# Expert weights in idle attention stacks, and tables of place in 128 columns

## What was changed

In the first mixture `stackQ` becomes 128 partitions high, and a view of it (`stack_w`) holds the weights of four groups. Groups 0 to 2 go to the ring as before, groups 3 to 6 to the stack once the last scores of the first segment have been made, and groups 7 to 15 to the ring again, each when the group before it in its place is done. The constant rows of `stackQ` are overwritten by weights, so VectorE sets them again for each buffer, during experts 16, 18 and 20, and the loads of the second segment's first three steps wait for that. In the second mixture the place (1 to 256) becomes a place in 1 to 128 and two flags that say in which half it lies; the table compares with 128 numbers, and the values are multiplied by each flag and stand side by side, 10 columns in place of 5.

```diff
--- before.py
+++ after.py
...
 WRING = 3
+WSTACK = 4
...
-        stackQ = sb("stackQ", [ALL_ROWS, 3, NH, S], BF16)
+        stackQ = sb("stackQ", [P, 3, NH, S], BF16)
...
         wd_b = sb("wd_b", [P, WRING, GRP, 2, D])
+        stack_w = stackQ[:, :, :, :].rearrange("p b h t -> p (b h t)").bitcast(F32)\
+            .rearrange("p (g w e n) -> p g w e n", g=WSTACK, w=3, e=GRP)
...
-        slot_of = arena[:, 0:NT * K1].bitcast(BF16).rearrange("p (n t s) -> p n t s", n=2, t=NT)
+        slot_of = arena[:, 0:NT * P].bitcast(BF16).rearrange("p (n t s) -> p n t s", n=2, t=NT)
...
         x_slots = slot_tiles
+        half_vals = xT_all[:, 2 * K1:2 * K1 + NT * E1 * SB * NVAL // 2].bitcast(BF16)\
+            .rearrange("p (e t c v) -> p e t c v", e=E1, t=NT, c=SB)
...
         we_loaded = [s_(f"we_loaded{j}") for j in range(WRING)]
+        ws_loaded = s_("ws_loaded")
...
             "y_gated", "y_high", "y_left", "y_mid", "y_split", "token_of_ready", "added", "final_ready"))
+        def ring_of(g):
+            return g % WRING if g < WRING else (g - WRING - WSTACK) % WRING
+        def loads_of(g):
+            return 1 if g < WRING else 2 + (g - WRING - WSTACK) // WRING
+        def in_stack(g):
+            return WRING <= g < WRING + WSTACK
+        def weights_of(g):
+            if in_stack(g):
+                wg, wu, wd = (stack_w[:, g - WRING, w, :, :] for w in range(3))
+                return wg, wu, wd.rearrange("p e (h d) -> p e h d", h=2)
+            r = ring_of(g)
+            return wg_b[:, r, :, :], wu_b[:, r, :, :], wd_b[:, r, :, :, :]
...
-                if g >= WRING:
-                    sp.wait_ge(e_down, GRP * (g - WRING + 1))
-                r, e = g % WRING, slice(GRP * g, GRP * (g + 1))
-                sp.dma_start(wg_b[:, r, :, :], a["L0_ffn_wg"][e].rearrange("e d h -> d e h")).then_inc(we_loaded[r], 16)
-                sp.dma_start(wu_b[:, r, :, :], a["L0_ffn_wu"][e].rearrange("e d h -> d e h")).then_inc(we_loaded[r], 16)
-                sp.dma_start(wd_b[:, r, :, :, :], a["L0_ffn_wd"][e].rearrange("e (h p) d -> p e h d", p=P))\
-                    .then_inc(we_loaded[r], 16)
+                if g == WRING:
+                    sp.wait_ge(e_full, 16 * SEGMENTS[0][1])
+                elif g >= WRING + WSTACK:
+                    before = g - WRING - WSTACK if g < 2 * WRING + WSTACK else g - WRING
+                    sp.wait_ge(e_down, GRP * (before + 1))
+                e, loaded = slice(GRP * g, GRP * (g + 1)), ws_loaded if in_stack(g) else we_loaded[ring_of(g)]
+                wg, wu, wd = weights_of(g)
+                sp.dma_start(wg, a["L0_ffn_wg"][e].rearrange("e d h -> d e h")).then_inc(loaded, 16)
+                sp.dma_start(wu, a["L0_ffn_wu"][e].rearrange("e d h -> d e h")).then_inc(loaded, 16)
+                sp.dma_start(wd, a["L0_ffn_wd"][e].rearrange("e (h p) d -> p e h d", p=P)).then_inc(loaded, 16)
             def first_mixture():
-                for g in range(WRING):
+                for g in range(WRING + WSTACK):
...
                                  y_rows[:, e % 2, :, :]).then_inc(y_stored[e % 2], 16)
-                    if e % GRP == GRP - 1 and e // GRP + WRING < NGRP:
-                        load_experts(e // GRP + WRING)
+                    g = e // GRP
+                    if e % GRP == GRP - 1 and not in_stack(g):
+                        after = g + WRING + WSTACK if g < WRING else g + WRING
+                        if after < NGRP:
+                            load_experts(after)
...
                     sp.wait_ge(e_full, 16 * (n - 2))
-                else:
+                if SEGMENTS[1][0] <= n < SEGMENTS[1][0] + 3:
+                    sp.wait_ge(q_rows_ready, n - SEGMENTS[1][0] + 4)
+                if n < 3:
...
                     dst = psE[:, at % 3, i * S + q0:(i + 1) * S]
-                    mm = pe.matmul(dst, stackK[:, buf, h, kb * P:(kb + 1) * P], stackQ[:, buf, h, q0:S],
+                    mm = pe.matmul(dst, stackK[:, buf, h, kb * P:(kb + 1) * P], stackQ[0:ALL_ROWS, buf, h, q0:S],
...
                     if e < E0:
-                        r, j, g, m = e // GRP % WRING, e % GRP, e // CAST, e % CAST
+                        j, g, m = e % GRP, e // CAST, e % CAST
+                        wg, wu, _ = weights_of(e // GRP)
                         if j == 0:
-                            pe.wait_ge(we_loaded[r], 48 * (e // GRP // WRING + 1))
+                            if in_stack(e // GRP):
+                                pe.wait_ge(ws_loaded, 48 * WSTACK)
+                            else:
+                                pe.wait_ge(we_loaded[ring_of(e // GRP)], 48 * loads_of(e // GRP))
...
                         rows = slotT[g % 2].rearrange("p (j e a) -> p e j a", e=CAST, a=ROWS)[:, m, :, :]
-                        for w, at in ((wg_b, 0), (wu_b, 512)):
+                        for w, at in ((wg, 0), (wu, 512)):
...
                                                .rearrange("p (j a) -> p j a", a=ROWS),
-                                               w[:, r, j, h * P:(h + 1) * P], rows, start=True, stop=True)
+                                               w[:, j, h * P:(h + 1) * P], rows, start=True, stop=True)
...
                         d = e - 1
-                        r, j = d // GRP % WRING, d % GRP
+                        _, _, wd = weights_of(d // GRP)
...
                                 mm = pe.matmul(psM[0:HC, d % 2, c * P:(c + 1) * P],
-                                               hT[:, d % 2, h, c * HC:(c + 1) * HC], wd_b[:, r, j, h, :],
+                                               hT[:, d % 2, h, c * HC:(c + 1) * HC], wd[:, d % GRP, h, :],
...
                         pe.wait_ge(xs_ready, e - 1)
-                    for c in range(SB):
-                        for t in range(NT):
-                            mm = pe.matmul(psA[:, c * NVAL:(c + 1) * NVAL], slot_of[:, e % 2, t, c * P:(c + 1) * P],
-                                           vals[:, e, t, :], start=t == 0, stop=t == NT - 1)
+                    for t in range(NT):
+                        mm = pe.matmul(psA[:, 0:SB * NVAL], slot_of[:, e % 2, t, :],
+                                       half_vals[:, e, t, :, :].rearrange("p c v -> p (c v)"),
+                                       start=t == 0, stop=t == NT - 1)
...
                                       psW[:, e % 2, 512:512 + 2 * CAP], ALU.mult).then_inc(e_h, 1)
+                    at = e - GRP * (WRING + WSTACK + 1)
+                    if at >= 0 and at % 2 == 0 and at // 2 < 3:
+                        dve.wait_ge(e_down, GRP * (WRING + WSTACK))
+                        set_q_rows(at // 2)
...
                 link(dve.scalar_tensor_tensor(place[:, :, :], took[:, :, :], 1.0, flag[:, :, :], ALU.add, ALU.mult))
+                dve.tensor_scalar(flag[:, :, :], place[:, :, :], P + 0.5, None, ALU.is_lt)
+                link(dve.tensor_scalar(took[:, :, :], place[:, :, :], P + 0.5, None, ALU.is_gt))
+                link(dve.scalar_tensor_tensor(place[:, :, :], took[:, :, :], -float(P), place[:, :, :], ALU.mult, ALU.add))
...
                     dve.tensor_tensor(slot_of[:, e % 2, :, :],
-                                      count_up[:, 1:K1 + 1].rearrange("p (o s) -> p o s", o=1).broadcast_to([P, NT, K1]),
-                                      place[:, :, e:e + 1].broadcast_to([P, NT, K1]), ALU.is_equal)\
+                                      count_up[:, 1:P + 1].rearrange("p (o s) -> p o s", o=1).broadcast_to([P, NT, P]),
+                                      place[:, :, e:e + 1].broadcast_to([P, NT, P]), ALU.is_equal)\
...
                 link(dve.tensor_copy(vals[:, :, :, 3], by_expert(g_rest[:, :, :])))
-                dve.tensor_tensor(vals[:, :, :, 4], by_expert(g_rest[:, :, :]), vals[:, :, :, 3], ALU.subtract)\
-                    .then_inc(vals_ready, 1)
+                link(dve.tensor_tensor(vals[:, :, :, 4], by_expert(g_rest[:, :, :]), vals[:, :, :, 3], ALU.subtract))
+                for c, in_half in enumerate((flag, took)):
+                    mm = dve.tensor_tensor(half_vals[:, :, :, c, :], vals[:, :, :, :],
+                                           in_half[:, :, :].rearrange("p t (e o) -> p e t o", o=1)
+                                           .broadcast_to([P, E1, NT, NVAL]), ALU.mult)
+                mm.then_inc(vals_ready, 1)
```

## The computation

```python
xf = x.reshape(-1, h)
logits = xf @ router_w + router_b
scores = jax.nn.softmax(logits, axis=-1)
G, idx = jax.lax.top_k(scores.T, K)          # K = 256, for each of 8 experts
toks = xf[idx]
h1 = jax.nn.relu(jnp.einsum('ekh,ehf->ekf', toks, w1) + b1[:, None, :])
eo = jnp.einsum('ekf,efh->ekh', h1, w2) + b2[:, None, :]
contrib = (eo * G[..., None]).reshape(-1, h)
y = jnp.zeros_like(xf).at[idx.reshape(-1)].add(contrib)
```

## The kernel as it stood

| what | value |
|---|---|
| time, median of 3 (lowest, highest) | 760.17 us (758.02, 760.89) |
| profiled execution | 762.94 us |
| its span in the trace | 761.2 us |
| TensorE busy | 606.3 us (80%) |
| VectorE busy | 499.0 us (66%) |
| experts of the first mixture, in the span | about 336 to 412 us |
| second mixture, from the last choice of tokens to the end of its sums | about 670 to 746 us |
| TensorE busy, 340 to 353, 353 to 370, 370 to 393, 393 to 410 us | 12.90, 17.00, 21.03, 16.36 us |
| granted clock there, as a share of full speed | 1.00, 1.00, 1.00, 0.90 |
| DMA share there | 0.74, 0.88, 0.89, 0.61 |
| DMA rate there | 157, 257, 228, 180 GB/s |
| one memset of `stackQ` rows 64 to 75 (line 1814), 3 of them, all before 37 us | 1765 ns |
| the fetch product of the second mixture (line 1000), x16, at full clock | 0.38 us |

### Profiler output for the unedited kernel

One profiled execution on the slowest core, in us unless ns is written; L12 is line 12 of the kernel. 1 busy time (PEld: TensorE's weight loads), 2 busy tenths in 40 slices (PEclk: granted clock), 3 DMA queues, 4 the chain that ended last, 5 costly groups with the idle time before them and its releaser, 6 DMA issues.

```text
span 761.2 us, 16260 instructions
## 1 busy us (share of the span) xinstructions
PE 606.3 (80%) x5967; PEld 453.5 (60%) x5968; DVE 499.0 (66%) x1742; ACT 329.2 (43%) x698; POOL 202.9 (27%) x249
## 2 busy tenths in 40 slices
PE   3789999999999976669986035989999995257992
PEld 1667766666656554559986024767766653236992
DVE  3656899998998558764411237667999943666544
ACT  2145656666776632214433012546666661003430
POOL 5111110122221233076631755021111010035411
PEclk9998999999999977769999557989999996557996
DMA  4444554423331400018883144323333120001310
GB/s 115 112 112 101 150 117 110 104 58 84 95 94 35 127 2 28 1 38 226 251 197 113 45 118 108 90 62 90 94 84 75 27 86 28 0 12 49 106 33 28
DMA packets 66609, 64.76 MB, mean 85 GB/s; under 512 B 7977, under 2 KB 60898, under 8 KB 63650
## 3 DMA queue, kind: packets, MB, share of 16 engines
q1 hardware_dynamic: 63602, 57.68, 28.8%
q0 software_dynamic: 2928, 6.04, 3.9%
HBM read 51.14 MB, written 12.06 MB: 83 GB/s over the span
## 4 chain that ended last, share of the span: by engine, by line
PE 46%; DVE 22%; issue 11%; DMA 9%; POOL 5%; ACT 3%; SPq 2%; POOLq 0%; DVEq 0%; ACTq 0%
PE ps L688 6%; PE ps L709 5%; PE ps L666 5%; PE ps L899 4%; DVE ps L1351 4%; DMA stackK<-k_parts_dram 3%; PE ps L913 3%; PE ps L1011 2%; PE ps L691 2%; PE ps L721 2%; PE ps L985 2%; DMA wd_b<-in_L_ffn_wd 2%; PE ps L670 2%; DVE mx L1355 2%; POOL rstd L1974 2%
## 5 line engine op out<-in xcount | busy, mean ns | idle before, releaser
L1123 ACT ACTIVATE arena<-ps 128x512 f32<-128x512 f32 (+1 forms) x320 | 173.2, 554 | 85.1 <-PE ps L691 29.9
L688 PE MATMUL ps<-stackQ,stackK 76*128 76x256 bf16 (+1 forms) x640 | 143.9, 270 | 11.1 <-DMA stackQ<-mT 11.1
L666 PE MATMUL ps<-stackK,stackQ 73*128 73x256 bf16 (+1 forms) x640 | 129.7, 275 | 15.8 <-DMA stackK<-k_parts_dram 14.3
L1355 DVE TENSOR_REDUCE mx<-ps 128x2 f32<-128x256 f32 (+1 forms) x192 | 110.5, 596 | 43.2 <-PE ps L670 24.1
L1351 DVE CUSTOM_DVE_ANT_0 ps<-ps,given 128x256 f32<-128x256 f32 x256 | 100.9, 451 | 3.8 <-PE ps L666 3.6
L688 PEld LDWEIGHTS ps<-stackQ,stackK 76*128 76x128 bf16 x640 | 60.5, 99 | 64.9 <-issue 28.3
L709 PE MATMUL ps<-arena,v_aug 128*32 128x256 f32 (+1 forms) x1280 | 95.8, 373 | 1.9 <-ACT arena L1123 1.1
L1974 POOL TENSOR_TENSOR rstd<-var_eps,neg_half 128x2 f32<-128x2 f32 x36 | 25.4, 707 | 211.6 <-DVE var_eps L1412 211.5
L666 PEld LDWEIGHTS ps<-stackK,stackQ 73*128 73x128 bf16 x640 | 64.4, 103 | 24.9 <-DMA stackK<-k_parts_dram 15.1
L691 PE MATMUL ps<-givenT,ident_b 128*128 128x256 bf16 x256 | 63.3, 273 | 0.0
L1985 POOL DMA_INDIRECT slot_rows<-x_dram,tok x40 | 44.2, 1106 | 44.2 <-DVE tok L1623 34.1
(11 more groups left out here) (291 smaller groups left out, 1194.9 us busy)
## 6 DMA issues: line engine op xcount, KB each, us to landing
stackQ<-q_parts_dram SPq DMA_DIRECT2D x60, 192.0 KB
stackK<-k_parts_dram SPq DMA_DIRECT2D x20, 576.0 KB
wg_b<-in_L_ffn_wg SPq DMA_DIRECT2D x16, 256.0 KB, 3.7
wu_b<-in_L_ffn_wu SPq DMA_DIRECT2D x16, 256.0 KB, 4.1
wd_b<-in_L_ffn_wd SPq DMA_DIRECT2D x16, 256.0 KB, 4.6
q_parts_dram<-q_parts SPq DMA_DIRECT2D x60, 64.0 KB
k_parts_dram<-k_parts SPq DMA_DIRECT2D x20, 192.0 KB
slot_y_dram<-y_rows SPq DMA_DIRECT2D x32, 80.0 KB, 2.6
```

The lines of the kernel that those rows point to most:

```text
L666: mm = pe.matmul(dst, stackQ[0:KEY_ROWS, buf, h, qb * P:(qb + 1) * P], stackK[0:KEY_ROWS, buf, h, 0:kw], start=True, stop=kind in (KEYS, G ...
L688: mm = pe.matmul(dst, stackK[:, buf, h, kb * P:(kb + 1) * P], stackQ[:, buf, h, q0:S], start=True, stop=kind == KEYS)
L1123: act.activation(probsT[:, unit % 3, i:i + 2, q0:S], psE[:, at % 3, :].rearrange("p (h q) -> p h q", h=2)[:, :, q0:S], ACT.Exp, scale=SCAL ...
L1355: mm = dve.tensor_reduce(mx[:, qb, h:h + 2], psM[:, at % 3, :].rearrange("p (h k) -> p h k", h=2)[:, :, 0:kw], AX, ALU.max, negate=True)
```

## Measured

Faster: a run takes 0.62% less time than it did.

| what | before | after |
|---|---|---|
| median, both kernels run side by side, 20 executions each | 760.82 us | 757.36 us |
| lowest, highest | 756.84, 767.63 us | 753.10, 762.72 us |
| ratio after / before, 95% interval | | 0.9938 (0.9918 to 0.9957) |
| profiled execution, its span | 762.94, 761.2 us | 757.86, 756.1 us |
| TensorE busy | 606.3 us | 603.1 us |

The account below looks back on a forecast made before the run. The prediction took TensorE as nearly saturated in the expert loop, with the DMA share near 0.89 and late weight reloads stopping it. Sum: 760.2 - 4.5 + 0.6 - 1.5 = 754.8 us, range 750.5 to 759.0.

Parts of the forecast that it names:

- Minus 4.5 us: the stop and its clock loss go.: First mixture's expert loop: moving four of thirteen reloads into the router ends TensorE's idle time and slow clock, minus 4.5 us.
- the stop of 2.6 us: Expert loop: TensorE idle 2.6 us for weights issued at 386.4 us that land 7.18 us later, expected to go.
- some 9 us ahead of their use: Expert loop: the ring's reload of weights was said to be issued only some 9 us before its use.
- The clock loss of 1.9 us: Expert loop: up and down products slowed by a low clock after TensorE's idle time, together 1.9 us, expected to go.
- 0.6 us of delay from the three memsets.: Expert loop: three VectorE memsets of 1.77 us mostly fit gaps but can meet the next cast's tables, plus 0.6 us.
- Net minus 1.5 us in the second mixture.: Second mixture: halved tables minus 2.2 us, added operations plus about 1.3 us, shorter fetches minus 0.6 us; net minus 1.5 us.
- the tables ahead of the first gather: Second mixture: two VectorE tables of 2.29 and 2.13 us halve, minus 2.2 us.
- the added small operations: Second mixture: three operations on the places and two products for the halved values add about 1.3 us.
- the late fetch products: Second mixture: later fetches halve from 0.38 us in a stretch that TensorE bounds, minus 0.6 us.
- The rival that was named: Memsets wholly between silu and down products, plus 5.3 us, TensorE's idle time stays, second-mixture gain eaten: about 765.5 us; slower 0.05.

Follow-up runs that it names:

- the stacks alone: Changed kernel with the second mixture as before, so only four groups of weights in the query stacks, against the kernel before: 760.90 us beside 760.61 us, ratio 1.0003.

## Looking back

### Why the prediction was right about the time and wrong about its cause

The time forecast was 754.8 us, in a range of 750.5 to 759.0 us; the changed kernel takes 757.36 us where the kernel before took 760.82 us beside it. The gain of 0.62% is of the forecast's direction and near its size, but it was to come for the most part from the expert loop of the first mixture, and as far as the runs can tell it comes wholly from the second mixture. That the time fell into the range was luck: 3.9 us were to come from the loop and did not, and the second mixture gave some 3.5 us more than the 1.5 us that were forecast for it, by an effect that the forecast did not have.

**The main cause.** In the second mixture VectorE writes tables of 8 x 256 columns in instructions of 2.28 us while GpSimd issues the gathers that TensorE waits for. A gather that begins under such an instruction ends 0.87 to 0.96 us after it, and takes 1.90 to 2.37 us in place of 1.00 us. With tables of 8 x 128 columns the instruction takes 1.22 us and the gathers at the start of the mixture 1.09 to 1.30 us. The second mixture fell from 86.26 to 81.30 us; some 3.8 us of that appear at gathers and at what waits for them, 0.5 us ahead of the first gather and 0.6 us in shorter fetch products. Three runs show it: with the tables' part of the change alone the ratio was 0.9939 (0.9911 to 0.9967) and the second mixture 81.51 us; with the full change but tables as wide as before it went back to 85.41 us; and with the wide tables of the kernel before merely written in four instructions each it fell to 82.66 us. (That last run is told by its trace; its ratio of 0.9976, with an interval of 0.9944 to 1.0007, fits a gain of 3.6 us and also none.) This is what the Trainium skill says in "SBUF — State Buffer": under "Who interferes with whom", that a VectorE instruction with two inputs in SBUF contends with a GpSimd instruction that reads SBUF, and under "SBUF: two separate sides", that whichever of the two starts first has the shared ports for its whole instruction while the other is fully blocked. The tables read `count_up` and `place`, both in SBUF, the gathers read their row numbers there, and the trace agrees, with 0.87 us from the table's end to the gather's. The Trainium skill's "Who interferes with whom" also infers that a two-input instruction leaves the writing of a transfer's descriptors alone. The gathers here were held all the same; which of their steps was held, the reading of the row numbers or the writing of descriptors, no run shows.

**"Minus 4.5 us: the stop and its clock loss go."** This step failed. The forecast read the stop of 2.6 us as a backlog built up by thirteen reloads in a row, which four fewer would drain. There was no backlog left to drain: the DMA share from 360 to 365 us fell from 0.95 to 0.36, no reload was issued from 356 to 375.5 us, and TensorE still waited 0.84 and 2.03 us for weights. The forecast had the reloads issued some 9 us ahead of their use. For the group at which TensorE stood it was 5.7 us for the first transfer and 4.7 us for the last in the kernel before, while the last transfer of a group landed after 3.5 to 7.7 us, in the median 4.6 us. So the lead has no room for a slow transfer, with or without a backlog, and a transfer was slow in both kernels from 386 us on (7.2 us before, up to 7.6 us after). The reloads of groups 10 to 15 come with that same lead, and the stop hangs on them: with them left out the loop took 72.68 us in place of 76.46 us. Why the transfers were slow there stays open. Over the traces, the waits for weights sum to 2.6, 4.2 and 3.4 us in the three loops without the stacks and to 2.9, 1.9 and 1.7 us in the three with them and the memsets, so in the mean the stacks saved about 1.2 us of 3.4 us, though the two groups of traces overlap. The clock loss of 1.9 us was one execution's: the granted clock from 395 to 400 us was 0.69 in that trace and 1.00 in the changed kernel's, after a stop nearly as long, and it stayed at 1.00 after the stops of the other traces too, of up to 2.12 us without the stacks. A price seen once in one trace was put down as a steady one.

**"0.6 us of delay from the three memsets."** The mechanism was right, the size low: one wait of 1.06 us, where the memset of 1.76 us and the 1.23 us table of the next cast follow each other on VectorE. With the memsets moved behind the last expert the loop took 75.10 us, against 75.99 to 76.46 us (mean 76.18) with the stacks and memsets in the loop; without stacks it was 76.10 to 76.77 us (mean 76.43). So the first part's balance is about nil: some 1.2 us less of waiting for weights, 1.1 us more for VectorE, and small waits for turned tokens (0.24 us in the changed kernel, 1.22 us with the stacks alone). With the stacks alone the ratio was 1.0003 (0.9972 to 1.0033).

**"Net minus 1.5 us in the second mixture."** Wrong in size by a factor of three. The parts that were summed were about right: the tables ahead of the first gather shrank by 2.1 us (2.2 were said), the added small operations took most of it back, net 0.54 us at the first gather (0.9 were said), and the late fetch products went from 0.38 to 0.18 us each (0.4 us in the stretch that TensorE bounds, 0.6 were said). What was missing is the effect on another engine. The summed lengths say nothing of a gather of 1.00 us that takes 2.3 us because a table runs at the same time; the mean of the gathers on the profile's page of the kernel before, 1459 ns (1134 ns after), beside the 1.00 us of the undisturbed ones, was there to be seen.

**The rival that was named**, a slower kernel of 765.5 us with the three memsets wholly in the path (plus 5.3 us), the stop staying and no gain in the second mixture, was right about the stop. Of the memsets it had 1.06 us, and the second mixture gained 4.96 us.

### What to carry to other kernels

When VectorE works beside indirect gathers of GpSimd, look in the timeline for gathers that take more than their undisturbed time, and subtract the end of the VectorE instruction above them from the gather's end: a nearly constant difference (0.87 to 0.96 us here) points to a hold. Then keep VectorE's two-input instructions short there, by less work or simply by cutting one into pieces, which here made the stage 3.6 us shorter at the price of 0.2 us on VectorE for a table. Buffers that are loaded early take away only the reloads they replace: ask which reload the stop waits for, whether that one gets more lead, and measure the lead as the time from its issue to the moment at which the engine wants it.

### What the runs showed of the hardware that was not expected

- The hold on GpSimd ends between back-to-back VectorE instructions: under four pieces that together took 2.49 us the gathers took 1.05 to 1.51 us, under one of 2.28 us they took 1.90 to 2.37 us.
- The hold goes both ways. In the kernel before, one gather began just ahead of a pair of comparisons on VectorE, and it was the comparisons that took longer, 2.24 us where they took 1.41 us elsewhere:

```profile
707.26 1.00 POOL L2021 DMA_INDIRECT slot_rows<-x_dram,g_eq  x1 [0.30 <-issue]
707.28 2.24 DVE L1750 TENSOR_SCALAR arena<-XI,g_eq 128x1024 bf16<-128x1024 f32 x2 [2.11 <-PE ps L1011]
```

With the wide tables in four pieces a gather began 0.16 us ahead of one table, which then took 3.42 us in place of 2.49 us. These comparisons have one input and one number for each partition, and they hold gathers too: under them a gather took 1.41 us and ended 0.86 us after them.
- From 390 to 395 us the DMA engines were 98 to 99% busy in both kernels and moved little. The queues after, in that stretch (packets, MB, share of 16 engines):

```profile
q0 software_dynamic: 89, 0.18, 58.3%
q1 hardware_dynamic: 965, 0.59, 39.7%
```

The last gathers of the cast, 0.18 MB in 89 packets, took more engine time than 0.59 MB of weights and stores; before, it was 45.9% for 0.19 MB. From 385 to 390 us 0.14 MB of such gathers took 16.6%. Reloads beside them are not needed for it: with the reloads of groups 10 to 15 left out, 0.20 MB of gathers took 35.4% from 380 to 385 us. Why these are slow was not tested; that run shows that they stop nothing by themselves.
- The second mixture of the changed kernel took 79.23, 81.30, 81.51 and 82.08 us in the four traces that have it, and TensorE's clock makes most of that spread. The granted clock is 0.50 at the start of the second mixture in all eight traces and rises to 1.00 some 19 to 28 us later; in two of them it falls back once for a few us. A set of an expert's up products takes up to 3.62 us at the low clock and 1.89 us at the high one:

| up products at the low clock | tables as before | split in four | tables of 128 columns |
|---|---|---|---|
| of two experts | 86.26, 86.20 us | 82.66 us | 81.30, 81.51, 82.08 us |
| of one expert | 85.41 us | | 79.23 us |

Within a row the gain of the narrow tables is 4.1 to 5.0 us and 6.2 us, and that of the split ones about 3.6 us. The 0.85 us by which the wide tables in the changed kernel lay under the kernel before stand between the two rows and are not read as a gain.
